# RWKV mixing and a mixture of experts on one core: norm scaling and router parts moved to ScalarE, norm constants to GpSimd, loads and chunk 0 in another order

## The chip, the cores and the metric

The kernel runs on one core of a Trainium2 chip. The metric is the device time of one execution in microseconds, as the median of several runs. The kernel is written as one instruction stream for each engine, with semaphores between them: TensorE (PE) multiplies, VectorE (DVE) and ScalarE (ACT) compute elementwise, GpSimd (POOL) too, and SyncE (SP) issues the transfers.

## The reference

The input x is (2, 1024, 128) in float32: 2 sequences, 1024 tokens, width 128.

```
xn  = layernorm(x) * gamma + beta
k, v, r = xn @ Wk, xn @ Wv, xn @ Wr
kv  = k * v
csum = cumsum over t of kv * sigmoid(decay)^t
wkv = sigmoid(first) * kv + sigmoid(decay) * csum shifted by one token
x   = layernorm(x + (sigmoid(r) * wkv) @ Wo)

hn  = layernorm(x) * ln1_w + ln1_b            # attention over the 2 sequences,
q, k, v = hn @ in_w.T + in_b                  # 16 heads of width 8, causal:
x1  = x + softmax(q k / sqrt(8)) v @ out_w.T + out_b   # sequence 0 sees itself, 1 sees both
hn2 = layernorm(x1) * ln2_w + ln2_b
p   = softmax(hn2 @ router_w.T)               # 8 experts, the 2 best are kept
y   = sum over e of gate_e * (gelu(hn2 @ w1[e]) @ w2[e])     # 128 -> 256 -> 128
out = layernorm(x1 + y)
```

The reference reads the first axis, of length 2, as the axis along which attention runs, and each token as a batch element. So a softmax is over at most two scores, and the kernel writes it with a tanh of their difference.

## The kernel before

Tokens are worked in 8 chunks c of 128 tokens, of both sequences: 256 columns. A chunk passes through these steps, each of them a small function with the chunk as its argument:

- `stats0`, `moments0`, `variance0` (VectorE), `rstd0` (GpSimd, power -0.5), `xn_rows` (VectorE: subtract the mean, multiply by rstd), `turn_xn` (TensorE transposes), `xnT_cols` (ScalarE: gamma and beta), `make_k`, `make_v`, `make_r` (TensorE), `k_copy`, `r_gate` (ScalarE), `kv_product` (VectorE), `wkv_ins` (GpSimd), `scan`, `wkv_sum`, `mix_gated` (VectorE), `make_mix` (TensorE).
- `u_sum`, `stats1`, `moments1`, `variance1` (VectorE), `negate_mean`, `rstd1`, `shifts` (GpSimd), `hn_rows`, `xp_rows` (ScalarE: rows times rstd plus shift), `turn_hn`, `hnT_cols`, `make_qo`, `make_kv`, `q_copy`, `hd_cols`, `qk_product`, `make_score`, `score_tanh`, `pv_product`, `make_att`, `x1_begin`, `x1_end`. `xb_rows` and `res_rows` are GpSimd additions; chunk 0's hn is made by `hn_first` on VectorE.
- `stats2_of`, `moments2_of`, `variance2`, `rstd2`, `hn2_rows` (VectorE), `turn_hn2`, `hn2T_cols`, `high_x` (ScalarE), `low_x` (VectorE), `make_logits`, and the router on 16 columns.
- For each expert e, with k = 8c + e: `up(k)` (6 matmuls with 256 columns: w1 and x are each split in a high and a low part, 3 products), `gelu(k)` on ScalarE, `down(k)` (4 matmul calls, shown as 8), `add(k)` on VectorE, which adds the gated result to `res`. Then `stats3`, `moments3`, `variance3`, `rstd3`, `out_rows`, and the store.

Norms are numbered: 0 makes xn, 1 hn and xp, 2 hn2, 3 the output. Each engine executes its functions in an order written out by hand at the end of its block (lines 312, 430, 617 and 957 onwards); an engine works strictly in this order. So chunks overlap: while the experts of chunk c run on TensorE, the mixing and attention of chunks c+1 and c+2 stand between them in the lists.

Waits that matter: `up(k)` waits for `gelu(k-2)`, `gelu(k)` for `up(k)` and for `down(k-4)` (four buffers of `hid`), `down(k)` for `gelu(k)` and `add(k-2)`, `up(0)` to `up(7)` for `low_w1(0)` to `low_w1(7)` (VectorE, line 705), which wait for `high_w1` (ScalarE, line 349), which waits for w1's transfer (line 200). `keep_busy(n)` and `begin_busy(n)` are n matmul calls of constants whose result nobody reads (line 461; two shown per call). Transfers are issued by SyncE one after the other: x of chunk 0, the four mixing weights, gamma and beta, x of chunk 1, attention and router weights, six columns, `out_b_rows`, w1, x of chunks 2 and 3, w2, x of chunks 4 to 7.

## Time and profile before

| | before |
|---|---|
| median of 3 runs | 167.15 us (167.04 to 167.42) |
| profiled execution: own time | 166.39 us |
| its span, first to last instruction | 164.7 us |
| TensorE busy | 155.4 us (94%) |
| VectorE busy | 132.7 us (81%) |
| ScalarE busy | 81.0 us (49%) |
| GpSimd busy | 49.9 us (30%) |
| variance on VectorE (line 659), 40 of them, mean | 0.21 us |
| negation on GpSimd (line 280), 8 of them, mean | 0.22 us |
| a pair of row scalings on ScalarE (line 328), at 112.52 | 0.88 us |
| waits of TensorE by releaser, all | 7, together 3.3 us, the last ahead of 25.59 us |

The span lies inside the execution; the rest of the time is around it. Busy times of matmuls are modelled and overlap, so the start of one matmul to the start of the next says more than a duration. A matmul in float32 is shown as two, since it passes twice. Line numbers are those of the kernel before.

### The profile page before, as it was taken

The numbers are of one execution on the slowest core, as the hardware profiler recorded it, in microseconds if no ns is written. First come the engines' busy times: TensorE is split into PE (matmuls) and PEld (weight loads), VectorE is DVE, ScalarE is ACT, GpSimd is POOL, SyncE is SP. The second block draws the span as 40 slices with busy tenths as digits, with TensorE's granted clock in tenths as the row PEclk, the third lists the DMA queues.
The fourth block names the chain that finished last, engine by engine and source line by source line (L and its number), as shares of the span: only waits on it lengthen the run. The fifth ranks groups of instructions, "written<-read, shape, count | busy, mean of one in ns | idle before, by whom it ended". The sixth has DMA issues, their size and how long they took to land.

```text
span 164.7 us, 3957 instructions
## 1 busy us (share of the span) xinstructions
PE 155.4 (94%) x1243; PEld 149.4 (91%) x1243; DVE 132.7 (81%) x586; ACT 81.0 (49%) x183; POOL 49.9 (30%) x85
## 2 busy tenths in 40 slices
PE   7898899999999999999999999999999999999960
PEld 7777588999999999999999999999999999999960
DVE  2767889899989889899988798987797988786452
ACT  3240835865483459348542575366626473434210
POOL 6304552342333335035503062307150333101001
...
## 3 DMA queue, kind: packets, MB, share of 16 engines
...
HBM read 3.74 MB, written 1.05 MB: 29 GB/s over the span
## 4 chain that ended last, share of the span: by engine, by line
PE 76%; DVE 8%; SPq 5%; DMA 4%; issue 3%; ACT 1%; POOLq 0%; POOL 0%; DVEq 0%
PE D L613 34%; PE Z L599 8%; PE Z L600 7%; PE Z L601 7%; PE KR L457 5%; DMA w_sb<-in_L_ffn_w 4%; PE AT L457 4%; PE QK L457 3%; PE TV L457 2%; SPq L198 2%; PE Z L590 1%; PE Z L594 1%; PE Z L591 1%; PE AT L454 1%; SPq L189 1%
## 5 line engine op out<-in xcount | busy, mean ns | idle before, releaser
L613 PE MATMUL D<-w_sb,hid 128*128 128x128 f32 x512 | 65.8, 276 | 0.0
L613 PEld LDWEIGHTS D<-w_sb,hid 128*128 128x128 f32 x512 | 61.7, 192 | 0.2
L427 ACT ACTIVATE hid<-Z 128x512 f32<-128x512 f32 x64 | 38.0, 597 | 40.9 <-PE D L613 25.9
L935 DVE SCALAR_TENSOR_TENSOR res<-D,gates,res 128x128 f32<-128x128 f32 x128 | 38.8, 345 | 12.7 <-PE D L613 11.5
L248 POOL TENSOR_TENSOR rstd<-var_eps,neg_half 128x2 f32<-128x2 f32 (+1 forms) x32 | 25.4, 795 | 42.8 <-DVE var_eps L659 42.4
L599 PE MATMUL Z<-x_hi,w_hi 128*128 128x256 f32 x112 | 36.0, 322 | 0.1
L600 PE MATMUL Z<-x_lo,w_hi 128*128 128x256 f32 x112 | 31.5, 281 | 0.0
L601 PE MATMUL Z<-x_hi,w_lo 128*128 128x256 f32 x112 | 31.4, 281 | 0.0
L599 PEld LDWEIGHTS Z<-x_hi,w_hi 128*128 128x128 f32 x112 | 21.2, 189 | 0.9 <-issue 0.3
L600 PEld LDWEIGHTS Z<-x_lo,w_hi 128*128 128x128 f32 x112 | 21.2, 189 | 0.2
L601 PEld LDWEIGHTS Z<-x_hi,w_lo 128*128 128x128 f32 x112 | 21.1, 189 | 0.0
L461 PE MATMUL D<-ones 128*128 128x128 f32 x78 | 12.3, 314 | 1.0 <-POOL ones L213 1.0
L461 PEld LDWEIGHTS D<-ones 128*128 128x128 f32 x78 | 11.4, 227 | 1.0 <-POOL ones L213 1.0
L310 POOL TENSOR_TENSOR res<-xp,x 128x256 f32<-128x256 f32 x8 | 5.8, 730 | 21.3 <-DVE x L823 21.3
L457 PE MATMUL KR<-xnT,mix_wT 128*128 128x256 f32 x32 | 10.4, 407 | 0.0
L280 POOL TENSOR_SCALAR neg_mean<-moments 128x2 f32<-128x2 f32 x8 | 1.8, 224 | 27.7 <-DVE moments L655 27.7
L659 DVE TENSOR_SCALAR var_eps<-moments 128x2 f32<-128x2 f32 x40 | 7.8, 213 | 1.4 <-DVE moments L655 0.3
L304 POOL TENSOR_TENSOR xb<-xp,att_b_rows 128x256 f32<-128x256 f32 x8 | 6.0, 746 | 8.9 <-ACT xp L328 8.9
L295 POOL TENSOR_TENSOR wkv_in<-kv,decay_tab 128x256 f32<-128x256 f32 x7 | 5.3, 758 | 9.5 <-DVE kv L731 9.5
L328 ACT ACTIVATE hn<-u_rows,shift,rstd 128x128 f32<-128x128 f32 x14 | 6.1, 486 | 2.4 <-POOL shift L287 2.4
L328 ACT ACTIVATE xp<-u_rows,shift,rstd 128x128 f32<-128x128 f32 x16 | 6.9, 479 | 0.0
L748 DVE TENSOR_TENSOR_SCAN csum<-ones,csum,wkv_in 128x128 f32<-128x128 f32 x16 | 6.8, 467 | 0.1
...
## 6 DMA issues: line engine op xcount, KB each, us to landing
...
```

What stands on the lines that cost most here:

```text
L248: pool.tensor_tensor(rstd[:, n, c % R, 0:kinds], var_eps[:, n, c % R, 0:kinds], neg_half[:, 0:kinds], ALU.pow).then_inc(ln_rstd[n], 1)
L328: return nc.scalar.activation(dst, src, ACT.Identity, bias=bias, scale=scale)
L427: nc.scalar.activation(hid[:, k % HG, :, :].rearrange("p t n -> p (t n)"), Z[k % 2][:, :], ACT.Gelu).then_inc(hid_set, 1)
L457: return nc.tensor.matmul(dst, wT, src, start=True, stop=True)
L461: nc.tensor.matmul(D[1][:, 0:P], ones[:, :], ones[:, :], start=True, stop=True)
L599: nc.tensor.matmul(z[:, t * N:(t + 1) * N], w1_hi[:, e, f], hi, start=True, stop=False)
L600: nc.tensor.matmul(z[:, t * N:(t + 1) * N], w1_hi[:, e, f], lo, start=False, stop=False)
L601: last = nc.tensor.matmul(z[:, t * N:(t + 1) * N], w1_lo[:, e, f], hi, start=False, stop=True)
L613: last = nc.tensor.matmul(D[k % 2][:, b * P:(b + 1) * P], hid[:, k % HG, t, b * P:(b + 1) * P], w2_sb[:, e, t, :], start=(t == 0), stop=(t ...
L659: return dve.tensor_scalar(var_eps[:, n, c % R, to], moments[:, n, c % R, :, 1], scale, add, ALU.mult, ALU.add)
L748: last = dve.tensor_tensor_scan(csum[:, b, c * TB + 1:(c + 1) * TB + 1], ones[:, 0:TB], wkv_in[:, c % R, b, :], csum[:, b, c * TB:c * TB + ...
L935: last = dve.scalar_tensor_tensor(out=res[:, c, b, :], in0=D[k % 2][:, n * P:(n + 1) * P], scalar=gates[:, c, b, e:e + 1], in1=res[:, c, b ...
```

## The change

- SyncE issues x of chunks 2 and 3 ahead of w1, and `out_b_rows` ahead of the six columns. The last chunk is stored in two halves, the second one issued by ScalarE.
- The scaling of rows for norms 0, 2 and 3 goes from VectorE to ScalarE (`xn_rows`, `hn2_rows`, `out_rows`), in the form rows times rstd plus shift, for all chunks but the first of norms 0 and 2 and the last of norm 3. The variance plus epsilon, the negated mean and the shift of these norms are computed on GpSimd.
- The router: ScalarE halves the logits as it copies them, takes tanh(top - logit) with the row's largest value as bias (this replaces a subtraction on VectorE), copies the two best and makes the denominator.
- Chunk 0: `xnT` and `hn2T` on VectorE; `turn_hn2(0)` transposes twice, into two banks, and `high_x_first` makes `x_hi` from the second one; `wkv_in_first` waits for 3 of 6 steps of the decay table.
- `turn_xn`, `make_v`, `make_k`, `make_r` of chunk 2 stand ahead of `up(0)`; `up` and `down` alternate more; `begin_busy(10)` instead of 7, and fewer `keep_busy`.
- The last `down` is in two halves in two banks, with `add_last`, `stats3_last`, `moments3_last`, `out_last` for each half.

```diff
-            sp.dma_start(w1_sb[:, :, :], w1.rearrange("e h f -> h e f")).then_inc(ld_w1, 16)
             load_x(2, 2, 4)
+            sp.dma_start(w1_sb[:, :, :], w1.rearrange("e h f -> h e f")).then_inc(ld_w1, 16)
...
+            def variance(c, n, scale, add, to=0):
+                return pool.tensor_scalar(var_eps[:, n, c % R, to], moments[:, n, c % R, :, 1], scale, add, ALU.mult, ALU.add)
...
+            def negate(c, n):
+                wait(pool, shift_set[n], c + (1 if n in (1, 3) else 0) - R)
+                pool.tensor_scalar(neg_mean[:, n, c % R], moments[:, n, c % R, :, 0], -1.0, None,
+                                   ALU.mult).then_inc(neg_mean_set[n], 1)
...
+            def shift_one(c, n, count):
+                pool.wait_ge(ln_rstd[n], c + 1)
+                pool.wait_ge(neg_mean_set[n], count)
+                pool.tensor_tensor(shift[:, n, c % R, 0], rstd[:, n, c % R, 0], neg_mean[:, n, c % R],
+                                   ALU.mult).then_inc(shift_set[n], 1)
...
+            def normalize(dst, rows, c, n, done):
+                for b in range(B):
+                    last = affine(dst[:, b, :], rows[:, b, :], rstd[:, n, c % R, 0, b:b + 1], shift[:, n, c % R, 0, b:b + 1])
+                last.then_inc(done, 1)
...
+            def high_x_first():
+                act.wait_ge(hn2_turned_first, 1)
+                affine(x_hi[:, 0, :], D[0][:, 0:N], LN2W, LN2B).then_inc(x_hi_set, 1)
...
+            def route_tanh(c):
+                act.wait_ge(top_set, c + 1)
+                for b in range(B):
+                    last = nc.scalar.activation(l_tanh[:, c, b, :], lg[:, c, b, :], ACT.Tanh, bias=top[:, c, b, 0:1],
+                                                scale=-1.0)
+                last.then_inc(l_tanh_set, 1)
...
+            def store_last():
+                act.wait_ge(last_set, 2)
+                nc.scalar.dma_start(out.rearrange("b (c p) h -> p c b h", p=P)[:, NC - 1, 1],
+                                    res[:, NC - 1, 1, :]).then_inc(stored, 16)
```

TensorE's list, its beginning, one chunk and its end:

```diff
-            begin_busy(7); turn_mix_weights(); turn_xn(0); keep_busy(3); make_v(0); make_k(0); turn_att_weights()
...
-            make_k(1); make_score(0); make_r(1); make_att(0); keep_busy(14); turn_hn2(0); keep_busy(1); make_mix(1)
-            make_logits(0); up(0); up(1); up(2); up(3); turn_xn(2); down(0); turn_hn(1); down(1); make_qo(1)
...
+            begin_busy(10); turn_mix_weights(); turn_xn(0); keep_busy(2); make_k(0); make_v(0); turn_att_weights()
+            make_r(0); turn_rout_weights(); fold_value_out(); keep_busy(5); make_mix(0); fold_att_bias()
+            keep_busy(7); turn_xn(1); keep_busy(1); turn_hn(0); make_k(1); make_v(1); make_qo(0); make_kv(0)
+            keep_busy(1); make_score(0); make_r(1); turn_xn(2); make_att(0); keep_busy(5); make_v(2); keep_busy(2)
+            make_mix(1); turn_hn2(0); make_k(2); make_logits(0); make_r(2); up(0); up(1); turn_xn(3); up(2); up(3)
...
+            down(27); up(32); make_logits(4); down(28); turn_hn(5); up(33); turn_xn(6); down(29); make_qo(5)
+            make_kv(5); make_k(6); up(34); make_score(5); make_v(6); down(30); up(35); make_att(5); down(31)
+            make_r(6); up(36); down(32); up(37); down(33); make_mix(6); turn_hn2(5); up(38); down(34); up(39)
...
+            down(61); up(63); down(62); down_last(0); down_last(1)
```

The beginning of the lists of VectorE, ScalarE and GpSimd after:

```
VectorE
            first_constants(); stats0(0); moments0(0); variance0_first(); sigmoid_negate(); xn_first()
            sigmoid_end(); xnT_first(); decay_begin(); decay_double(1); decay_double(2); stats0(1); kv_product(0)
            wkv_in_first(); scan(0); wkv_sum(0); mix_gated(0); decay_double(3); moments0(1); decay_double(4)
            u_sum(0); stats1(0); moments1(0); variance1_first(); variance1_second(); att_bias_rows()
            decay_double(5); stats0(2); hn_first(); moments0(2); stats0(3); moments0(3); hd_cols(0); qk_product(0)
            kv_product(1); x1_begin(0); stats2_of(0, 0); pv_product(0); moments2_of(0, 0); scan(1); x1_end(0)
            stats2_of(0, 1); moments2_of(0, 1); variance2_first(); wkv_sum(1); mix_gated(1); hn2_first(); low_w1(0)
            u_sum(1); hn2T_first(); stats1(1); low_x(0); moments1(1); low_w1(1); low_w1(2); low_w1(3); kv_product(2)
ScalarE
            mix_weights(); k_copy(0); att_weights(); r_gate(0); rout_weights(); value_out_weights(); xn_rows(1)
            xnT_cols(1); hnT_cols(0); xp_rows(0); q_copy(0); k_copy(1); xn_rows(2); score_tanh(0); high_w1(0)
            high_w1(1); high_w1(2); xnT_cols(2); r_gate(1); high_w1(3); xn_rows(3); high_x_first(); k_copy(2)
            logits_copy(0); r_gate(2); gelu(0); gelu(1); route_tanh(0); hn_rows(1); xp_rows(1); hnT_cols(1)
GpSimd
            variance0(1); rstd0(1); negate_mean0(1); shift0(1); negate_mean1(0); rstd1_first(); rstd1_second()
            shift1(0); variance0(2); rstd0(2); negate_mean0(2); shift0(2); variance0(3); xb_rows(0); rstd0(3)
            wkv_ins(1); negate_mean0(3); shift0(3); res_rows(0); rstd2(0); variance1(1); rstd1(1); negate_mean1(1)
```

## Rows read from the trace of the kernel before

**Rows 1.** By stretch: us; busy PE, PEld, DVE, ACT, POOL; clock; DMA; GB/s

```profile
60.00:100.00 40.00, 40.00 (x335) 39.27 (x334) 35.24 (x167) 22.95 (x54) 13.67 (x21) 1.00 0.02 5
```

**Rows 2.** Timeline of TensorE around the first `up`: start us, us, what

```profile
21.45 3.29 PE L461 MATMUL D<-ones 128*128 128x128 f32 x28
...
26.51 0.36 PE L590 MATMUL Z<-x_hi,w_hi 128*128 128x256 f32 x1
```

**Rows 3.** Timeline of TensorE, its first 11 us

```profile
1.05 3.36 PE L461 MATMUL D<-ones 128*128 128x128 f32 x14 [1.05 <-POOL ones L213]
5.07 1.08 PE L454 MATMUL Z<-ident,mix_w 128*128 128x128 f32 x4 [0.66 <-DMA mix_w<-in_L_attn_Wo]
...
8.51 1.06 PE L457 MATMUL KR<-xnT,mix_wT 128*128 128x256 f32 x2
...
10.40 0.70 PE L457 MATMUL KR<-xnT,mix_wT 128*128 128x256 f32 x2
```

**Rows 4.** Timeline of VectorE, chunk 0: kv, mixed, hn, x1_end, hn2

```profile
10.01 0.43 DVE L731 TENSOR_TENSOR kv<-TV,k_cols 128x256 f32<-128x256 f32 x1 [1.23 <-ACT k_cols L362]
...
12.62 0.43 DVE L764 SCALAR_TENSOR_TENSOR mixed<-r_tanh,wkv 128x256 f32<-128x256 f32 x1
...
16.36 0.60 DVE L664 TENSOR_SCALAR hn<-u_rows,moments,rstd 128x128 f32<-128x128 f32 x2 [0.39 <-POOL rstd L248]
...
21.72 0.29 DVE L823 SCALAR_TENSOR_TENSOR x<-QK,x 128x128 f32<-128x128 f32 x1
...
24.02 0.60 DVE L664 TENSOR_SCALAR hn<-x,moments,rstd 128x128 f32<-128x128 f32 x2 [0.15 <-POOL rstd L248]
```

**Rows 5.** Timeline of GpSimd, `res_rows(0)` and `rstd2(0)`

```profile
22.35 0.72 POOL L310 TENSOR_TENSOR res<-xp,x 128x256 f32<-128x256 f32 x1
23.24 0.74 POOL L248 TENSOR_TENSOR rstd<-var_eps,neg_half 128x2 f32<-128x2 f32 x1 [0.17 <-DVE var_eps L659]
```

**Rows 6.** The chain that ended last: start us, us, what

```profile
9.34 7.21 DMA w_sb<-in_L_ffn_w
...
29.91 0.22 PE TV L454 x2
...
33.05 0.43 PE TV L457 x2
```

**Rows 7.** Timeline of all engines, the tail

```profile
159.24 0.61 DVE L935 SCALAR_TENSOR_TENSOR res<-D,gates,res 128x128 f32<-128x128 f32 x2 [0.35 <-PE D L613]
...
161.07 0.70 POOL L248 TENSOR_TENSOR rstd<-var_eps,neg_half 128x2 f32<-128x2 f32 x1 [10.72 <-DVE var_eps L659]
...
162.43 0.37 SPq L207 DMA_DIRECT2D out<-res  x1
```

**Rows 8.** Groups by form: count, busy us, mean ns, idle before

```profile
L248 POOL TENSOR_TENSOR rstd<-var_eps,neg_half 128x2 f32<-128x2 f32 x25 | 18.1, 724 | 37.5 <-DVE var_eps L659 37.3
L248 POOL TENSOR_TENSOR rstd<-var_eps,neg_half 128x4 f32<-128x4 f32 x7 | 7.4, 1052 | 5.3 <-DVE var_eps L659 5.1
L328 ACT ACTIVATE hn<-u_rows,shift,rstd 128x128 f32<-128x128 f32 x14 | 6.1, 486 | 2.4 <-POOL shift L287 2.4
L664 DVE TENSOR_SCALAR xn<-x_rows,moments,rstd 128x128 f32<-128x128 f32 x16 | 5.6, 390 | 0.0
L280 POOL TENSOR_SCALAR neg_mean<-moments 128x2 f32<-128x2 f32 x8 | 1.8, 224 | 27.7 <-DVE moments L655 27.7
```

**Rows 9.** Timeline of TensorE: double `up` at 121, alternating at 138

```profile
121.16 0.39 PE L599 MATMUL Z<-x_hi,w_hi 128*128 128x256 f32 x1
...
122.06 0.39 PE L599 MATMUL Z<-x_hi,w_hi 128*128 128x256 f32 x1
...
138.66 0.37 PE L599 MATMUL Z<-x_hi,w_hi 128*128 128x256 f32 x1
...
139.45 1.05 PE L613 MATMUL D<-w_sb,hid 128*128 128x128 f32 x8
140.26 0.36 PE L599 MATMUL Z<-x_hi,w_hi 128*128 128x256 f32 x1
```

567 lines of the change are left out of this document (323 added, 244 removed).

## The prediction

> **What bounds the kernel now.** I read the profile in five steps. The table of stretches comes first: from 60 to 100 us TensorE is busy all 40 of 40 us, at its higher clock level, while VectorE is at 88%, ScalarE at 57% and GpSimd at 34% [rows 1]. The table of the waiting times of TensorE (not shown as rows) names no wait after the first FFN matmul at 26.51 [rows 2]. So from there to the last matmul, near 159, the kernel costs what TensorE's queue holds. Only three things shorten it: an earlier `up(0)`, less work behind `up(0)`, or a shorter tail after the last matmul. An engine that is not TensorE counts only where TensorE's in-order queue waits for it.
>
> Second, TensorE's first 11 us. 14 matmuls of two constants take 3.36 us, 0.24 each; a pair over 256 columns takes 1.06 us at 8.51 and 0.70 us at 10.40 [rows 3]. The granted clock is printed as 1.00 throughout, but the durations say that the array runs at 1.2 GHz until about 10 and at 2.4 GHz after it. Before the rise the engine had worked from 1.05, stood still for 0.66 us ahead of 5.07 for the weights, and worked again.
>
> Third, the chain of chunk 0 on VectorE: the product `kv` starts at 10.01 (I call this moment K), `mixed` at 12.62 (K+2.6), `hn` at 16.36 (K+6.35), `x1_end` at 21.72 (K+11.7), `hn2` at 24.02 (K+14.0) [rows 4]. `up(0)` is at K+16.5 [rows 2]. While this runs, TensorE fills its time with dummy matmuls, 28 in one place [rows 2].
>
> Fourth, who makes that chain wait: GpSimd does `res_rows(0)` for 0.72 us first and `rstd2(0)` from 23.24 [rows 5]. The expert weights w1 are issued at 9.34 and take 7.21 us [rows 6].
>
> Fifth, the tail: last add at 159.24 (0.61 us for two halves), `rstd` on GpSimd at 161.07, the store issued at 162.43 [rows 7].
>
> **The change, part by part.** All times are sums of rows; I add 0.04 to 0.15 us for each handover between engines, as in the gaps of [rows 4, 5].
>
> *Until K.* `begin_busy` goes from 7 to 10: 20 dummies at 0.23 us end at 5.65, past the 5.07 at which the weights were there [rows 3], so `turn_mix_weights` starts some 0.6 late. Behind it, `keep_busy` is one shorter, `make_k(0)` precedes `make_v(0)`, and `xnT` of chunk 0 is made by VectorE beside ScalarE's copy of `mix_wT` instead of behind it. At the low clock: weights turned 6.75, xn turned 7.2, xnT 7.7, dummies out of the way 7.9, k made near 9.0, v near 9.8, K = 9.9: a gain of 0.1. If the clock rises sooner because the hole ahead of 5.07 is filled, each of the two 1.06 us pairs shrinks towards 0.70 [rows 3] and the turns with them: K = 9.0, a gain of 1.0. I take half way, 0.55, since the trace shows a rise after unbroken work but not what a filled hole does.
> The Trainium skill ("TensorE: Matmul & The Clock Gate", part 1) says that the slow clock is the default and that activity releases it. By it the gain would be the 1.0, with the fallback of 0.1 if the moment of the rise does not move; nothing else here hangs on it.
>
> *K to `up(0)`.* Up to `mixed` nothing changes (K+2.6). `make_mix(0)` goes ahead of the folded bias, but `u_sum(0)` finds VectorE busy with `decay_double(3)`, `moments0(1)`, `decay_double(4)`, so it stays at K+3.95. `hn_first` has `att_bias_rows`, `decay_double(5)` (0.49) and `stats0(2)` ahead of it: 0.25 late, K+6.6. `make_k(1)` and `make_v(1)`, 0.43 each [rows 6], stand ahead of `make_qo(0)`: q at K+8.75, `qk` K+9.5 (before, `qk` at the same moment), so the 0.25 vanishes in waiting that was there. ScalarE now has `xn_rows(2)` (0.86 for two halves [rows 8]) ahead of `score_tanh(0)`: +0.1. GpSimd now carries `variance0(2)`, `rstd0(2)`, negation, shift, `variance0(3)`, `rstd0(3)` ahead of `wkv_ins(1)`: 3 x 0.22 to 0.25, 2 x 0.72 and one shift [rows 8], so `wkv_in(1)` is ready at K+11.75. `scan(1)` (0.86) has been put ahead of `x1_end(0)`: it runs from K+11.85 and `x1_end` from K+12.65, which is 0.95 later than before. `res_rows(0)`, `rstd2(0)` still follow in that order, but `wkv_sum(1)` and `mix_gated(1)` fill the wait: hn2 ends at K+15.25, 0.65 later than before.
> From there: before, 1.9 us to `up(0)` (turn, `hn2T`, copy to `x_hi`, one behind the other). After, two turns into two banks, `x_hi` by ScalarE and `hn2T` by VectorE side by side; but `low_w1(0)` and `u_sum(1)` come before `hn2T` on VectorE, and in TensorE's queue `make_k(2)` (which waits for `u_sum(1)`), `make_logits(0)` and `make_r(2)` (which waits for `k_copy(2)` on ScalarE) stand ahead of `up(0)`: 0.8 + 0.57 + 0.4 + 0.45 = 2.25 us. `up(0)` is at K+17.5, 0.95 later relative to K. With K 0.55 sooner: **+0.4 us**. Bounds: -0.05 (K 1.0 sooner) and +0.85; if GpSimd is quick enough for the scan to cost nothing, 0.5 less.
>
> *What is behind `up(0)`.* `turn_xn(2)`, `make_v(2)`, `make_k(2)`, `make_r(2)` now stand ahead of it, where before there were dummies: 0.22 + 3 x 0.43 = **-1.5 us** [rows 6]. Chunk 1's part was ahead of `up(0)` already. This works only since rows of chunks 2 and 3 no longer queue behind w1; the loads of x need two issues of 0.47 us, so w1 lands near 17.5 to 18 instead of 16.6 [rows 6]. Its first reader, `high_w1(0)`, has been put behind `score_tanh(0)` at K+10.7 = 20, so that delay is covered by 2 us. Without this cover it would go onto `up(0)` whole.
>
> *Order of the FFN.* The same 64 `up` and 64 `down` (the last in two halves), but interleaved. I counted neighbours in both queues: `up` directly behind `up` 18 times before, 6 after; `down` behind `down` 13 and 5. Starts of neighbours: two `up` in a row 0.90 us each time the second one has to wait, 121.16 to 122.06; alternating 0.79 and 0.81, 138.66 to 140.26 [rows 9]. But other double `up`s start 0.79 apart too. So 12 fewer times between 0 and 0.11 us: 0 to 1.3, I take **-0.7 us**. The mean of the 18 spacings is 0.83, and the stream of before, 132.4 us, is 3.3 us over the sum of the smallest spacings (64 x 1.60 + 26.7), so such small waits are there to be had.
>
> *Norms moved.* 21 pairs of row scalings (xn, hn2, out) go from VectorE (0.60 a pair where nothing disturbs it [rows 4]) to ScalarE (0.49 each, 0.86 to 0.88 a pair as they overlap) [rows 8]. With 36 variances (0.21 each, from the table ahead), and the router's subtraction, copy and denominator, VectorE loses about 27 of 132.7 us; ScalarE gains about 22 on 81.0 (three tanh, copy and denominator parts included), and GpSimd 36 variances, 21 negations and 21 shifts at 0.2 [rows 8], 17 us on 49.9. None comes near TensorE. I cost it at nothing; the cover is the room in TensorE's queue. The tightest place of a steady chunk, by the lists, is from `make_att(c)` to `turn_hn2(c)`: the queue now holds three `down`, two `up`, one r and one mix: 5.05 us. The chain needs x1_end 0.5, `res_rows` 0.8, variance and negation 0.5, rstd 0.8, shift 0.3 [rows 5, 8], `hn2_rows` 0.95: about 3.95. The room left is 1.1 us. Before, the same chain had no negation, no shift and a 0.6 us scaling. The second place, `make_mix` to `turn_hn`, has 5.65 us of queue against 4.5 with the 1.05 us rstd [rows 8].
> The rows give 0.60 us a pair on VectorE and 0.86 on ScalarE. The Trainium skill ("ScalarE: Activation LUTs", rules for kernel authors) says to do multiplications and additions on VectorE, not on ScalarE. By that rule the moves are a loss of some 5 us of engine time; by the rows it is a loss only if ScalarE gets onto TensorE's path, which is the slower rival.
>
> *Tail.* `add_last(1)` handles half a chunk after the last matmul: 0.3 less than the 0.61 [rows 7]. The variance is now on GpSimd: +0.05 to 0.1. The store is in two halves, the second issued by ScalarE at about the time of before; ScalarE issues no DMA in this trace, I take SyncE's 0.37 [rows 7]. **-0.2 us**, between -0.5 and +0.3.
>
> **Sum.** +0.4 - 1.5 - 0.7 - 0.2 = -2.0 us. The profiled execution had a span of 164.7 and its own time of 166.39, 0.76 below the median of 167.15; I apply the difference to the median: **165.15 us**.
>
> **Rivals.** A change under 0.2%, 0.33 us, can't be told from none here.
> *Half the gain is given back (2 in 10).* The order brings nothing, the clock rises when it did (K -0.1), and a few waits of 0.1 to 0.2 us come in where ScalarE's queue has a pair of 0.86 us ahead of a `gelu`. A `gelu(k)` waits for `down(k-4)`, which now stands right behind `up(k)`; one more `down` and `up` (1.6 us) is all there is before `up(k+2)`, against 0.7 for `gelu`. For: three more such pairs in each chunk. Against: in the list of calls the pairs stand beside `gelu`s whose `down` is later anyway. Sum: +0.85 - 1.5 + 0.5 - 0.2 = -0.4 to -1, so 166.2 to 166.8.
> *Slower: the hn2 chain gets onto the path (1 in 10).* If queues on GpSimd and ScalarE hold the chain up more than the 1.1 us of room, TensorE stands in front of `turn_hn2` in each of chunks 2 to 7. It cancels the 2.0 us at 0.33 us a chunk, which is 1.45 us of queueing: one rstd and one pair of scalings ahead of it. At 2 us of queueing, it is 6 x 0.9 - 2.0 = +3.4: 170.5. For: GpSimd's queue now has four norms' small operations in order. Against: its busy share grows only to some 40%.
> *Larger gain (1.5 in 10).* The rise of the clock moves (K -1.0) and half of the 3.3 us of small waits go: -0.05 - 1.5 - 1.7 - 0.3 = -3.5: 163.6.
> *The forecast holds (5.5 in 10)*, within 164.4 to 165.9.
>
> **Range and chances.** Leaving out 2 in 10 (the worse part of the slower rival, the far end of the larger gain, some of the half gain's top) gives 163.7 to 166.9. Faster by more than 0.2%: 0.83; within: 0.06; slower: 0.11.
>
> **What the profile after would show.** `up(0)` between 26.5 and 27.4, and k and v of chunk 2 ahead of it. K between 9.0 and 9.9; durations of TensorE's pairs tell when the clock rose. TensorE from `up(0)` to its last matmul about 130.2 us instead of 132.45. No wait of TensorE above 0.3 us before `turn_hn2`. VectorE near 106 us, ScalarE 103, GpSimd 67. From last matmul to the end 5.2 to 5.5. What would make me wrong: waits of TensorE for ScalarE's hn2 or hnT, `high_w1` waiting for w1 after 20 us, or `up(0)` later than 28.

## The result and the profile after

The changed kernel takes **162.0 us** (median of 4 runs, 161.56 to 162.35) against 167.09 us of the kernel before on the same chip (4 runs, 166.96 to 167.42). The ratio is 0.969, with a 95% interval of 0.966 to 0.973: 5.1 us less, where 2.0 were forecast, and below the range's lower end of 163.7.

The profiled execution took 162.35 us, with a span of 160.6. The profiled one of before took 166.39 with a span of 164.7. So the two traces differ by 4.1 us, and the medians by 1.0 more: the profiled execution of before lies 0.7 under its median, the one of after 0.35 over its own. The further 1.0 us is therefore not in any difference between these two traces, and the section on why comes back to it.

I cut each span at two moments, the start of `up(0)` and the end of the last `down`, both from the timeline of TensorE:

| us | before | after | difference | forecast |
|---|---|---|---|---|
| start to `up(0)` | 26.51 | 26.05 | -0.46 | +0.4 |
| `up(0)` to the end of the last `down` (the stream) | 132.69 | 129.69 | -3.00 | -2.2 |
| last `down` to the end (the tail) | 5.5 | 4.9 | -0.6 | -0.2 |

Within the front, `kv` of chunk 0 (the moment K) is at 8.98 instead of 10.01 and `up(0)` at K+17.07 instead of K+16.50. The stream is the robust number: in four traces of kernels with the lists of before behind `up(0)` it is 132.66 to 132.69 us, and in six with those of after 129.67 to 129.69. The front varies from run to run by over a microsecond: K lies between 8.14 and 9.34 in the thirteen traces with the changed kernel's beginning, and at 8.75, 10.01 and 10.02 in those of the kernel before with 7 dummies asked for.

TensorE's first 10 us after, in answer to [rows 3]: start, us, engine, line, operation, tiles.

```profile
1.05 4.63 PE L597 MATMUL D<-ones 128*128 128x128 f32 x20 [1.05 <-POOL ones L222]
...
7.77 0.67 PE L593 MATMUL KR<-xnT,mix_wT 128*128 128x256 f32 x2 [0.18 <-DVE xnT L890]
```

The pair over 256 columns costs 0.67 us at 7.77, where it cost 1.06 at 8.51 before. So the array had its higher level (2.4 GHz) from about 7 on, in place of 10.

VectorE's chunk 0 after, in answer to [rows 4]:

```profile
8.98 0.42 DVE L897 TENSOR_TENSOR kv<-TV,k_cols 128x256 f32<-128x256 f32 x1 [0.20 <-PE TV L593]
...
11.60 0.43 DVE L930 SCALAR_TENSOR_TENSOR mixed<-r_tanh,wkv 128x256 f32<-128x256 f32 x1
...
15.26 0.58 DVE L825 TENSOR_SCALAR hn<-u_rows,moments,rstd 128x128 f32<-128x128 f32 x2
...
20.29 0.86 DVE L914 TENSOR_TENSOR_SCAN csum<-ones,csum,wkv_in 128x128 f32<-128x128 f32 x2 [0.26 <-POOL wkv_in L371]
21.07 0.27 DVE L992 SCALAR_TENSOR_TENSOR x<-QK,x 128x128 f32<-128x128 f32 x1
...
23.15 0.60 DVE L825 TENSOR_SCALAR hn<-x,moments,rstd 128x128 f32<-128x128 f32 x2
```

`mixed` at K+2.6 stands where it was forecast, and `hn` at K+6.3 is 0.3 us sooner than the K+6.6 of the forecast. `scan(1)` does stand ahead of `x1_end(0)` and waits for GpSimd, but 0.26 us only; `hn2` starts at K+14.2, 0.2 later than before and not 0.65.

GpSimd and TensorE ahead of `up(0)`, in answer to [rows 5] and [rows 2]:

```profile
19.53 0.73 POOL L371 TENSOR_TENSOR wkv_in<-kv,decay_tab 128x256 f32<-128x256 f32 x1
```

```profile
25.22 0.58 PE L593 MATMUL AT<-rout_wT,hn2T 128*128 128x8 f32 x4
25.70 0.70 PE L593 MATMUL KR<-xnT,mix_wT 128*128 128x256 f32 x2
26.05 0.47 PE L739 MATMUL Z<-x_hi,w_hi 128*128 128x256 f32 x1
```

k, the logits and r of chunk 2 stand between the turn and `up(0)`: from the start of `hn2` to `up(0)` there are 2.90 us, against 2.49 before.

The variances, now on GpSimd, in answer to [rows 8] (count | busy us, mean ns | idle before), and the stretch from 60 to 100 us, in answer to [rows 1]:

```profile
L293 POOL TENSOR_SCALAR var_eps<-moments 128x2 f32<-128x2 f32 x36 | 7.1, 198 | 37.5 <-DVE moments L816 26.6 <-DVE moments L1099 8.7
```

```profile
60.00:100.00 40.00, 40.00 (x337) 39.54 (x335) 30.29 (x128) 27.84 (x73) 15.09 (x38) 1.00 0.04 12
```

VectorE is busy 76% of this stretch instead of 88%, ScalarE 70% instead of 57%, GpSimd 38% instead of 34%. TensorE shows 40.00 of 40 both times. That figure was full before and is full now, and yet the stream is 3 us shorter: it does not show what was saved.

The tail, in answer to [rows 7]:

```profile
155.53 0.35 DVE L1087 SCALAR_TENSOR_TENSOR res<-D,gates,res 128x128 f32<-128x128 f32 x1
155.80 0.34 DVE L1087 SCALAR_TENSOR_TENSOR res<-TV,gates,res 128x128 f32<-128x128 f32 x1
...
157.25 0.70 POOL L259 TENSOR_TENSOR rstd<-var_eps,neg_half 128x2 f32<-128x2 f32 x1
...
158.61 0.37 ACTq L558 DMA_DIRECT2D out<-res  x1
```

Measured from the end of the last `down`, the last add begins at +0.06 instead of +0.04, but with one half to do instead of two; `rstd` begins at +1.5 instead of +1.9, and the last store is issued at +2.9 instead of +3.2. From that issue to the end there are 2.0 us instead of 2.3; each store now moves half the bytes.

### The profile page after: what moved, and what is told of

It reads as the page before. It is cut to its first block, busy times and chain, and to the rows that moved or that the text cites. A ratio compares the mean times of both kernels' runs of the same rounds, so it can differ in the third digit from the quotient of the medians.

```text
span 160.6 us, 4030 instructions
## 1 busy us (share of the span) xinstructions
PE 152.4 (95%) x1233; PEld 147.8 (92%) x1233; DVE 113.5 (71%) x486; ACT 98.5 (61%) x247; POOL 64.8 (40%) x163
## 4 chain that ended last, share of the span: by engine, by line
PE 87%; DVE 5%; POOL 3%; issue 2%; POOLq 1%; DVEq 0%
PE D L762 35%; PE Z L748 8%; PE Z L750 8%; PE Z L749 8%; PE KR L593 7%; PE AT L593 5%; PE QK L593 3%; PE D L597 3%; PE TV L593 2%; PE Z L739 1%; PE Z L740 1%; PE Z L743 1%; PE AT L590 1%; POOL rstd L259 1%; DVE csum L914 1%
## 5 line engine op out<-in xcount | busy, mean ns | idle before, releaser
L1078 DVE SCALAR_TENSOR_TENSOR res<-D,gates,res 128x128 f32<-128x128 f32 x126 | 38.3, 345 | 20.7 <-PE D L762 19.3
L748 PE MATMUL Z<-x_hi,w_hi 128*128 128x256 f32 x112 | 36.7, 328 | 0.0
L293 POOL TENSOR_SCALAR var_eps<-moments 128x2 f32<-128x2 f32 x36 | 7.1, 198 | 37.5 <-DVE moments L816 26.6
L597 PE MATMUL D<-ones 128*128 128x128 f32 x66 | 11.1, 326 | 1.0 <-POOL ones L222 1.0
L371 POOL TENSOR_TENSOR wkv_in<-kv,decay_tab 128x256 f32<-128x256 f32 x7 | 5.2, 739 | 16.4 <-DVE kv L897 16.4
L321 POOL TENSOR_SCALAR neg_mean<-moments 128x2 f32<-128x2 f32 x29 | 6.5, 226 | 12.5 <-DVE moments L816 12.0
L597 PEld LDWEIGHTS D<-ones 128*128 128x128 f32 x66 | 10.4, 240 | 1.1 <-POOL ones L222 1.0
L593 PE MATMUL KR<-xnT,mix_wT 128*128 128x256 f32 x32 | 9.8, 388 | 0.3 <-DVE xnT L890 0.2
L414 ACT ACTIVATE hn<-x,shift,rstd 128x128 f32<-128x128 f32 x14 | 6.1, 486 | 4.1 <-POOL shift L353 4.1
L414 ACT ACTIVATE xn<-x_rows,shift,rstd 128x128 f32<-128x128 f32 x14 | 6.1, 486 | 3.2 <-POOL shift L353 3.2
```

Of the source, the lines that this page charges most:

```text
L293: return pool.tensor_scalar(var_eps[:, n, c % R, to], moments[:, n, c % R, :, 1], scale, add, ALU.mult, ALU.add)
L414: return nc.scalar.activation(dst, src, ACT.Identity, bias=bias, scale=scale)
L593: return nc.tensor.matmul(dst, wT, src, start=True, stop=True)
L597: nc.tensor.matmul(D[1][:, 0:P], ones[:, :], ones[:, :], start=True, stop=True)
L748: nc.tensor.matmul(z[:, t * N:(t + 1) * N], w1_hi[:, e, f], hi, start=True, stop=False)
L1078: last = dve.scalar_tensor_tensor(out=res[:, c, b, :], in0=D[k % 2][:, b * P:(b + 1) * P], scalar=gates[:, c, b, e:e + 1], in1=res[:, c, b ...
```

## Experiments

Each ratio is to the kernel before, run on the same chip.

**Tail alone.** The changed kernel with the old tail.

```diff
-            down(61); up(63); down(62); down_last(0); down_last(1)
+            down(61); up(63); down(62); down(63)
...
-            add_last(0); add_last(1); stats3_last(0); stats3_last(1); moments3_last(0); ...
+            add(63); stats3(7); moments3(7); out_last()
```

> The changed kernel with the end of before: down(63) and add(63) whole, stats3, moments3 and scaling of chunk 7 for both halves at once, one store by SyncE. The variance stays on GpSimd. The prediction priced the new tail at 0.2 us: 162.2. The two traces put 5.74 us behind the start-to-start end of TensorE's stream before and 5.0 after, so the rival says 0.6 to 0.8 us: 162.6 to 162.8.

Measured: 162.47 us (162.27 to 163.07), 0.973 [0.970, 0.976], tail 5.58 us against 4.86. The new tail is worth 0.7 us in the trace and 0.5 in the medians. The forecast's 0.2 was too small. The trace of this kernel shows where the difference lies:

```profile
155.15 0.61 DVE L1078 SCALAR_TENSOR_TENSOR res<-D,gates,res 128x128 f32<-128x128 f32 x2 [0.34 <-PE D L762]
...
157.07 0.70 POOL L259 TENSOR_TENSOR rstd<-var_eps,neg_half 128x2 f32<-128x2 f32 x1
...
158.43 0.37 SPq L216 DMA_DIRECT2D out<-res  x1
```

The last `down` ends at 155.12. VectorE has both halves of the add to do behind it, 0.61 us, and `rstd` begins at +1.95, as before the change; in the changed kernel one half is added while TensorE works on the other, and it begins at +1.5. From the last store's issue to the end there are 2.3 us, against 2.0 for the later of two halves.

**What holds chunk 0 of before.** Four kernels made from the one before, and two from the one after.

```diff
-            begin_busy(7); turn_mix_weights(); turn_xn(0); keep_busy(3); make_v(0); make_k(0); turn_att_weights()
+            begin_busy(10); turn_mix_weights(); turn_xn(0); keep_busy(3); make_v(0); make_k(0); turn_att_weights()
```

> The kernel before with begin_busy(10) in place of begin_busy(7), nothing else. Theory (the filled hole raises TensorE's clock sooner, near 7 instead of 10 us): chunk 0's chain starts about 1.0 us sooner as in the changed kernel (kv at 8.98 against 10.01), less what stands behind it, so 0.5 to 1.2 us faster than before. Rival (the moment of the rise belongs to the run, not to the dummies; three more dummies only hold up the transposes by 0.6 us): same or up to 0.6 us slower.

Measured: 166.84 us, 1.000 [0.998, 1.003]: nothing. The trace shows where a sooner K is lost. It is of an execution of 167.62 us, 0.8 over the median, so it shows more loss than most. K came 1.3 us sooner, at 8.71, and then TensorE stood before the folded bias:

```profile
13.52 0.46 PE L457 MATMUL Z<-att_wT,cols 128*128 128x128 f32 x2 [3.00 <-DMA out_b_rows<-in_L_ffn_out_proj_b]
...
14.03 0.85 PE L457 MATMUL KR<-mix_wT,mixed 128*128 128x128 f32 x4
14.68 3.38 PE L461 MATMUL D<-ones 128*128 128x128 f32 x16
```

`mixed` was ready at 11.7, but `make_mix(0)` stands behind `fold_att_bias` in TensorE's queue, and that waits 3.00 us for the load of `out_b_rows`, the last of the small ones. Moreover 16 dummies then take 3.38 us, 0.21 each, which is the lower level of the clock (1.2 GHz); in [rows 2] 28 of them take 3.29, 0.12 each. In this run the clock had been up from about 5 and fell back behind the 3 us of standing: the granted clock is 1.00 between 5 and 12.5 us, 0.85 from there to 15 and 0.56 from 15 to 18. The sooner K was lost twice.

That a sooner K brings nothing shows in another trace too, of a kernel that differs from the one before only in its stream (the one with nine triples made to alternate, below). It has the 7 dummies and the hole of before, and yet its clock was up at 5.16, so its K is at 8.75:

```profile
5.16 0.63 PE L454 MATMUL Z<-ident,mix_w 128*128 128x128 f32 x4 [0.76 <-DMA mix_w<-in_L_attn_Wo]
...
8.75 0.41 DVE L731 TENSOR_TENSOR kv<-TV,k_cols 128x256 f32<-128x256 f32 x1
...
13.01 0.46 PE L457 MATMUL Z<-att_wT,cols 128*128 128x128 f32 x2 [2.38 <-DMA out_b_rows<-in_L_ffn_out_proj_b]
...
26.70 0.36 PE L590 MATMUL Z<-x_hi,w_hi 128*128 128x256 f32 x1
```

With the same lists up to there, K came 1.26 us sooner than in [rows 4] and `up(0)` 0.19 us later than in [rows 2]. So in the kernel before `up(0)` did not hang on K.

```diff
-            turn_rout_weights(); make_r(0); fold_value_out(); keep_busy(4); fold_att_bias(); keep_busy(1)
-            make_mix(0); keep_busy(8); turn_xn(1); ...
+            turn_rout_weights(); make_r(0); fold_value_out(); keep_busy(5); make_mix(0); fold_att_bias()
+            keep_busy(8); turn_xn(1); ...
```

> The kernel before with fold_att_bias() behind make_mix(0) in TensorE's queue and att_bias_rows() behind variance1(0) on VectorE; begin_busy(7) stays. Theory (make_mix(0) stands behind the bias, which waits for the last column and out_b_rows to land at 12.7 to 13.5 us, and this pins chunk 0): 0.3 to 0.8 us faster than before, 166.2 to 166.7, more in runs in which the clock rises early. Rival (the bias costs nothing since mixed is ready at 13.05 only): same.

Measured: 167.09 us, 1.001 [0.999, 1.003]: nothing either. (On VectorE `att_bias_rows()` moved with it, behind `variance1(0)`.)

> The same with begin_busy(10). Theory (early clock and released bias pay only together, each alone meets the other's wait): make_mix(0) near 12.1 instead of 13.3, 1.0 to 1.5 us faster than before, 165.5 to 166. Rival (the rest of chunk 0, which waits for w1 and the rows of chunks 2 and 3 near 17 to 18 us, takes the gain back): 166.4 to 167.

Measured, with both edits: 166.78 us, 1.000 [0.998, 1.001]. `hn` is at 15.03 now, 1.3 sooner than in [rows 4], yet `up(0)` is at 26.6. The next gate shows on ScalarE:

```profile
16.66 0.62 ACT L349 CAST w_hi<-w_sb 128x512 fp32r<-128x512 f32 x1 [6.66 <-DMA w_sb<-in_L_ffn_w]
17.18 0.56 ACT L328 ACTIVATE xnT<-TV,cols 128x256 f32<-128x256 f32 x1
17.64 0.55 ACT L328 ACTIVATE hnT<-QK,cols 128x256 f32<-128x256 f32 x1
```

`high_w1(0)` waits until 16.66 for the expert weights, whose transfer of 7.21 us is in [rows 6], and `xnT_cols(1)` and `hnT_cols(0)`, whose inputs TensorE had turned by 15.9 and 16.4, queue behind it. So chunk 0 of before was held by three things one behind the other: the clock, the bias, the weights' cast. The release of the first, the second, or both only uncovers the next.

```diff
-            high_w1(0); xnT_cols(1); hnT_cols(0); xp_rows(0); q_copy(0); high_w1(1); k_copy(1); score_tanh(0)
-            high_w1(2); r_gate(1); high_w1(3); ...
+            xnT_cols(1); hnT_cols(0); xp_rows(0); q_copy(0); k_copy(1); score_tanh(0); high_w1(0); r_gate(1)
+            high_w1(1); high_w1(2); high_w1(3); ...
```

> The kernel before with begin_busy(10), the bias behind make_mix(0), and now also the rows of chunks 2 and 3 issued ahead of w1, high_w1(0) behind score_tanh(0), and low_w1(0) to low_w1(4) behind scan(1). Theory (chunk 0 was pinned one behind the other: clock, bias, then w1 and the rows landing near 17 to 18; all must be released): hn near 15.0, hn2 near 22.6, up(0) near 25.2 instead of 26.5 to 27.8, the stream 132.7 unchanged: 165.3 to 165.9 us. Rival (chunk 0 is bound by its engines as the prediction had it): 166.5 to 167.

Measured, with all three (and `low_w1` moved to match, x of chunks 2 and 3 ahead of w1): 165.6 us (165.5 to 166.12, 8 runs), 0.993 [0.991, 0.995], that is 1.3 us less. `up(0)` is at 25.69; the stream is 0.5 us longer, which was not expected, perhaps since casts now fall into it. The third release is two edits, the cast and the order of the loads; neither was tried without the other, nor without the first two releases.

```diff
-            make_r(0); turn_rout_weights(); fold_value_out(); keep_busy(5); make_mix(0); fold_att_bias()
+            make_r(0); turn_rout_weights(); fold_value_out(); keep_busy(5); fold_att_bias(); make_mix(0)
```

> The changed kernel with fold_att_bias() ahead of make_mix(0) and out_b_rows issued behind the six columns again. Theory: make_mix(0) is pinned to the landing of out_b_rows, near 12.8 to 13.5 instead of 12.08, all behind it 0.8 to 1.5 us later: 162.8 to 163.5. Rival (rows of chunks 2 and 3 no longer collide with it and it lands in time): 162.0 to 162.3.

Measured: the bias put back ahead of `make_mix(0)` in the changed kernel, `out_b_rows` loaded behind the six columns: 162.6 us (162.57 to 162.62), 0.974 [0.973, 0.976], 0.6 us given back; `up(0)` is at K+17.7 instead of K+17.1.

```profile
12.15 0.46 PE L593 MATMUL Z<-att_wT,cols 128*128 128x128 f32 x2 [0.95 <-DMA out_b_rows<-in_L_ffn_out_proj_b]
```

```diff
-            load_x(2, 2, 4)
             sp.dma_start(w1_sb[:, :, :], w1.rearrange("e h f -> h e f")).then_inc(ld_w1, 16)
+            load_x(2, 2, 4)
```

> The changed kernel with w1 issued ahead of the rows of chunks 2 and 3 again. Theory (the loads' order is what the new chunk 0 rests on): the rows land near 17.9 as before, stats0(2) stands on VectorE ahead of hn_first, which was ready at 15.26, so the chain and the whole stream come 2.5 to 3 us later: 164.5 to 165. Rival (the loads share the engines and the rows land early enough anyway): no more than 0.5 us.

Measured: 163.57 us (163.18 to 164.04), 0.980 [0.977, 0.984], 1.6 us given back, less than the 2.5 to 3 expected; `up(0)` is at K+18.1, which is 1.0 us of it, and the rest is not in this trace. The rows of chunk 2 land late behind w1, and `stats0(2)`, which reads them, stands in VectorE's queue ahead of `hn_first`:

```profile
15.75 0.49 DVE L810 BATCH_NORM_STATS2 stats<-x_rows 128x6 f32<-128x128 f32 x2 [0.98 <-DMA x_rows<-in_L_attn_x]
16.15 0.59 DVE L825 TENSOR_SCALAR hn<-u_rows,moments,rstd 128x128 f32<-128x128 f32 x2
```

**Fewer dummies at the start of the changed kernel**, 7 and 9 in place of 10.

```diff
-            begin_busy(10); turn_mix_weights(); turn_xn(0); ...
+            begin_busy(7); turn_mix_weights(); turn_xn(0); ...
```

> The changed kernel with begin_busy(7) in place of begin_busy(10). Theory of the filled hole: the clock rises near 10 again, kv starts near 9.9, the whole stream behind it 0.9 to 1.1 us later: 162.9 to 163.1 us. Rival (the rise belongs to the run): weights are turned 0.4 us sooner and nothing else moves: 161.6 to 162.0.

Measured with 7: 162.82 us, 0.974 [0.971, 0.977]; five runs stand at 162.7 to 162.9 and one at 161.56. With 9:

> The changed kernel with 9 in place of 8 dummy products ahead of the data at the start. Theory (the clock rises earlier in more of the runs and nothing is late for it): 161.5 to 162.0 us. Rival (the rise is already early enough, one product more delays the first transposition by 0.1 to 0.4 us): 162.0 to 162.4.

Measured: 161.84 us (161.49 to 161.96, 5 runs), 0.968 [0.966, 0.971]. (The expectation speaks of 9 in place of 8; the edit is 9 in place of 10.) It can't be told from the changed kernel with 10. The first turn shows the price of the hole, with 7 and with 9 dummies:

```profile
5.30 1.09 PE L590 MATMUL Z<-ident,mix_w 128*128 128x128 f32 x4 [0.90 <-DMA mix_w<-in_L_attn_Wo]
...
7.62 1.18 PE L593 MATMUL KR<-xnT,mix_wT 128*128 128x256 f32 x2
```

```profile
5.99 0.38 PE L590 MATMUL TV<-ident,xn 128*128 128x128 f32 x2
```

With the 0.90 us hole the pair costs 1.18 at 7.62 (lower level), without it the turn of `xn` at 5.99 already costs 0.38 instead of 0.63. But the hole does not decide alone: the trace at 5.16 above has a hole of 0.76 us and the higher level right behind it. Over all traces, the first pair of 256 columns costs 0.67 us in each of the fifteen with 18 or 20 dummies, and in one of the four with 14; the other three show 1.06, 1.06 and 1.18. So filling the hole goes with an early clock, and its price by the medians is 0.8 us (162.82 against 162.0).

**Chunk 2's products behind `up(0)` again.**

```diff
-            keep_busy(1); make_score(0); make_r(1); turn_xn(2); make_att(0); keep_busy(5); make_v(2); keep_busy(2)
-            make_mix(1); turn_hn2(0); make_k(2); make_logits(0); make_r(2); up(0); up(1); turn_xn(3); ...
+            keep_busy(1); make_score(0); make_r(1); turn_xn(2); make_att(0); keep_busy(5); keep_busy(4)
+            make_mix(1); turn_hn2(0); make_logits(0); up(0); make_v(2); make_k(2); up(1); make_r(2); ...
```

> The changed kernel with make_v(2), make_k(2) and make_r(2) behind up(0) and up(1), dummies in the place of make_v(2). Theory (work moved into the gap ahead of up(0) pays its own length): the stream takes 1.3 us more (131.0) and up(0) comes 0.6 to 0.9 sooner, since k and r stood ahead of it; 162.4 to 162.7 in all. Rival (the gap ahead of up(0) is as long without them): up(0) where it was, 163.3.

Measured: 162.44 us (2 runs), 0.973 [0.969, 0.978]. The stream is 130.94 us, 1.25 longer: the three products are worth 1.25 of the 1.3 that their rows give (3 x 0.43). `up(0)` comes at K+16.7 instead of K+17.1, so 0.4 of it is paid ahead of `up(0)`, where 0.6 to 0.9 was expected. `turn_xn(2)` stayed where the change put it.

**Order of `up` and `down`.** The changed kernel with nine of its sequences up, down, up, down made up, up, down, down, in TensorE's list alone.

```diff
-            make_r(5); up(28); down(24); up(29); down(25); turn_hn2(4); make_mix(5); up(30); down(26); up(31)
+            make_r(5); up(28); up(29); down(24); down(25); turn_hn2(4); make_mix(5); up(30); up(31); down(26)
```

> The changed kernel with nine triples up, down, up of chunks 2 to 6 turned into up, up, down, so that up stands directly behind up 15 times instead of 6 (18 in the kernel before) and down behind down 14 times instead of 5. Theory of the prediction (an up behind an up costs 0 to 0.11 us more): 0.3 to 1.0 us slower, 162.3 to 163.0. Rival (the small waits came from VectorE's adds and scalings, not from the order): no change, 161.8 to 162.1.

Measured: 163.66 us (163.3 to 163.78), 0.980 [0.979, 0.982]; the stream is 131.14 us, 1.45 longer, the front the same. This is more than the 0.3 to 1.0 us expected. The kernel before, with nine triples made to alternate:

> The kernel before with nine triples up, up, down of the channel groups made up, down, up, everything else as it was; up behind up falls from 18 to 12 places, down behind down from 13 to 10. Theory (the order is worth 0.16 us for each of the nine by itself): the stretch from up(0) to the end of the last down falls from 132.7 to about 131.2 us, the median from 166.9 to about 165.5. Rival (the order can be used only with the leaner VectorE of the changed kernel, because hn2 and the rotated buffers then come late): the stretch stays at 132.5 or more, 166.9 within 0.3, and TensorE shows a wait for VectorE or ScalarE that the kernel before has not.

Measured: 166.1 us (165.91 to 166.88, 10 runs), 0.994 [0.992, 0.996]; the stream is 132.03 us, 0.66 shorter, between what the expectation and its rival said.

Both are nine swaps of an `up` with a `down`, but they do not touch as many neighbours. In the changed kernel they make 9 more places where `up` stands directly behind `up` and 9 more where `down` stands behind `down`, 18 in all: 1.45 / 18 = 0.08 us each. In the kernel before they remove 6 and 3, since several of its `down`s had another function between them: 0.66 / 9 = 0.07 us each. Counted so, the order has nearly the same price in both kernels. Three of those nine swaps stand in the last chunk, where no attention follows; by place they were not taken apart. Where it goes can be seen at one place of the first of these kernels. The timeline of TensorE and VectorE at chunk 6 of the changed kernel:

```profile
99.22 0.47 PE L748 MATMUL Z<-x_hi,w_hi 128*128 128x256 f32 x1
...
100.12 1.06 PE L762 MATMUL D<-w_sb,hid 128*128 128x128 f32 x8
...
101.21 0.61 DVE L1078 SCALAR_TENSOR_TENSOR res<-D,gates,res 128x128 f32<-128x128 f32 x2 [0.21 <-PE D L762]
101.72 1.06 PE L762 MATMUL D<-w_sb,hid 128*128 128x128 f32 x8
101.74 0.42 DVE L930 SCALAR_TENSOR_TENSOR mixed<-r_tanh,wkv 128x256 f32<-128x256 f32 x1
...
102.62 0.61 PE L593 MATMUL KR<-mix_wT,mixed 128*128 128x128 f32 x4
```

and of the one with doubled ups:

```profile
99.82 0.47 PE L748 MATMUL Z<-x_hi,w_hi 128*128 128x256 f32 x1
...
100.72 0.29 PE L748 MATMUL Z<-x_hi,w_hi 128*128 128x256 f32 x1
...
101.44 1.95 PE L762 MATMUL D<-w_sb,hid 128*128 128x128 f32 x16
...
102.54 0.61 DVE L1078 SCALAR_TENSOR_TENSOR res<-D,gates,res 128x128 f32<-128x128 f32 x2 [0.93 <-PE D L762]
103.06 0.42 DVE L930 SCALAR_TENSOR_TENSOR mixed<-r_tanh,wkv 128x256 f32<-128x256 f32 x1
...
103.53 0.71 PE L593 MATMUL KR<-mix_wT,mixed 128*128 128x128 f32 x4
```

Here the second `up` costs nothing: the first takes 0.90 to the next instruction whether that is an `up` (100.72) or, in the changed kernel, a `down` (100.12, from an `up` at 99.22). What costs is that the first `down` of the two is later. Its `add` stands in VectorE's queue ahead of `mix_gated`, VectorE waits 0.93 us for it instead of 0.21, `mixed` starts 0.7 us later relative to the `up` (3.24 instead of 2.52), and TensorE begins the product of `mixed` 3.71 us after the first `up` instead of 3.40. This 0.3 us has no row in the table of waiting times: the modelled durations of the matmuls ahead of it run nearly up to the next one.

**Scalings back on VectorE.** In the changed kernel, all three (xn from chunk 4, hn2 from chunk 2, out 0 to 6), in places of my choice:

```diff
+            def hn2_rows(c):
+                wait(dve, hn2_turned, c + 1 - R)
+                normalize(hn2[:, c % R], x1[:, c % R], c, 2, hn2_set)
...
-            soft_inverse(2); gates_of(2); scan(4); wkv_sum(4); add(16); mix_gated(4); stats3(1); ...
+            soft_inverse(2); gates_of(2); scan(4); wkv_sum(4); add(16); out_rows(0); mix_gated(4); hn2_rows(3); stats3(1); ...
```

> The changed kernel with the scaling of rows of xn from chunk 4, hn2 from chunk 2 and the output of chunks 0 to 6 back on VectorE. Theory (the order alone makes the stream 1.5 us cheaper, the engine of the scaling nothing): 129.5 to 130.0 us from up(0) to the last matmul's end, as in the changed kernel (129.69), 161.8 to 162.4 in all. Rival (a less busy VectorE is part of it): the stream takes 0.5 to 1.5 us more.

Measured: 165.16 us (164.69 to 165.38), 0.989 [0.986, 0.993]; the stream is 132.92 us, 3.2 longer, twice the most that the rival allowed. Two waits are plain in its trace, both before `turn_hn2`, 1.8 us together; this is one of them:

```profile
69.10 0.42 DVE L939 SCALAR_TENSOR_TENSOR mixed<-r_tanh,wkv 128x256 f32<-128x256 f32 x1
69.44 0.60 DVE L823 TENSOR_SCALAR hn<-x,moments,rstd 128x128 f32<-128x128 f32 x2
...
70.09 0.44 PE L588 MATMUL AT<-ident,hn 128*128 128x128 f32 x2 [0.99 <-DVE hn L823]
```

So a part may be the place that I gave them. One kind at a time, in TensorE's order of the changed kernel:

> The changed kernel with the scaling of the output rows 0 to 6 back on VectorE (seven instructions of about 0.34 us more there), nothing else moved. Theory (the engine of the scaling costs TensorE nothing by itself): stream 129.7 to 130.0 us, median 162.0 to 162.4. Rival (VectorE is so full that each of them delays the next hn or hn2): stream 130.5 to 131, 163 to 163.5.

Measured, output alone: 162.77 us (2 runs), 0.974 [0.970, 0.979]; the stream is 130.52 us, 0.83 longer.

> The changed kernel with the scaling of the second norm's rows (chunks 2 to 7) back on VectorE, nothing else moved. Theory (what the earlier run that put all three scalings back lost came from hn falling behind other VectorE work, not from this one): stream 129.7 to 130.2 us. Rival (this one delays hn or hn2 of the next chunk, TensorE waits for VectorE at the attention's products): stream 131 to 132, 163.5 to 164.5.

Measured, second norm alone: 163.03 us (2 runs), 0.976 [0.971, 0.980]; the stream is 130.72 us, 1.03 longer. For the output it was as the rival said, and for the second norm the stream lies between the two, nearer to the rival. Then the second norm's scaling 1.2 us sooner in VectorE's queue (the edit against the run just told):

```diff
-            ... scan(5); wkv_sum(5); add(24); mix_gated(5); hn2_rows(4); ...
+            ... scan(5); hn2_rows(4); wkv_sum(5); add(24); mix_gated(5); ...
```

> The kernel with the second norm's scaling back on VectorE, where it stood behind scan, wkv_sum, one add and mix_gated of the next chunk and TensorE's stream was 130.72 us, now with the scaling of chunks 3 to 6 directly behind scan, 1.2 us sooner. Theory (the loss is VectorE's queue at this place, whatever stands first): hn2 is no longer waited for at its turn, but wkv, mixed come 0.6 us later and the product of mixed stands 0.1 us behind that turn, so the wait moves there; stream 130.3 to 130.9 us, median 162.6 to 163.1. Rival (only the place in the queue was bad, VectorE has the room): stream 129.7 to 130.0, 162.0 to 162.3.

Measured: 162.59 us (2 runs), 0.976 [0.973, 0.978]; the stream is 130.74 us, unchanged. The wait has moved:

```profile
100.34 0.60 DVE L824 TENSOR_SCALAR hn<-x,moments,rstd 128x128 f32<-128x128 f32 x2 [0.80 <-POOL rstd L259]
...
101.61 1.13 PE L761 MATMUL D<-w_sb,hid 128*128 128x128 f32 x8 [0.28 <-DVE res L1088]
...
102.29 0.41 DVE L940 SCALAR_TENSOR_TENSOR mixed<-r_tanh,wkv 128x256 f32<-128x256 f32 x1
...
102.76 0.71 PE L592 MATMUL KR<-mix_wT,mixed 128*128 128x128 f32 x4
```

`hn2` is early enough, and now a `down` waits 0.28 us for the add that frees its bank, and `mixed` is late. In this chunk the new place is too early as well: VectorE itself stood 0.80 us until GpSimd's `rstd` was there, and only then did the add and `mixed` follow. So both places cost 1.0 us. That VectorE has no room for 0.6 us anywhere between `scan` and `mix_gated` is likely but not shown, as no place between the two was tried. The Trainium skill ("Perfetto Trace Analysis", section "Optimizing Scalar/DVE Operations") says that where VectorE is saturated, moving some of its work to ScalarE may make sense. In the lists of the changed kernel these traces agree: a pair takes 0.86 us on ScalarE against 0.60 on VectorE, and having one kind there is still worth 0.8 to 1.0 us.

**A try at `up(0)` sooner.** The changed kernel with `rstd2(0)` ahead of `res_rows(0)` on GpSimd, `x1_end(0)` ahead of `scan(1)`, `hn2T` sooner, and `make_mix(1)`, `make_k(2)` and `make_r(2)` behind.

```diff
-            wkv_ins(1); negate_mean0(3); shift0(3); res_rows(0); rstd2(0); variance1(1); ...
+            wkv_ins(1); negate_mean0(3); shift0(3); rstd2(0); res_rows(0); variance1(1); ...
```

> The changed kernel with rstd2(0) ahead of res_rows(0) on GpSimd, x1_end(0) ahead of scan(1) and hn2_first ahead of wkv_sum(1) and mix_gated(1) on VectorE, and up(0) ahead of make_mix(1), make_k(2), make_r(2). hn2 0.7 us sooner, up(0) 1.4 to 1.6 sooner, make_mix(1), k and r of chunk 2 (1.3 us) behind it: 0.1 to 0.6 us faster, 161.4 to 161.9, if nothing waits for the later moments1(1); rival: turn_hn(1) then waits for it and gives 0.5 us back: 162.0 to 162.4.

Measured: 164.44 us (163.81 to 164.78), 0.985 [0.982, 0.988], 2.4 us slower than the changed kernel where 0.1 to 0.6 faster was expected. `up(0)` is at 24.84. Of the 1.2 us that this is sooner, 0.7 are the clock's, since K is at 8.25 in this trace; from K to `up(0)` there are 16.6 us instead of 17.1, so 0.5 were won, not the expected 1.4 to 1.6. The stream is 132.95, 3.3 longer. A sooner `up(0)` is worth little if what follows is not ready; which of the moved functions cost most was not taken apart.

```profile
21.93 1.00 DVE L825 TENSOR_SCALAR hn<-x,moments,rstd 128x128 f32<-128x128 f32 x2 [0.16 <-POOL rstd L259]
```

```profile
21.87 0.72 POOL L386 TENSOR_TENSOR res<-xp,x 128x256 f32<-128x256 f32 x1
```

Even the scaling itself paid: started beside GpSimd's `res_rows`, the two halves took 1.00 us instead of 0.60.

The trace of the kernel before has four such pairs, each beside GpSimd's product `wkv_in`; this is one:

```profile
49.66 1.00 DVE L664 TENSOR_SCALAR xn<-x_rows,moments,rstd 128x128 f32<-128x128 f32 x2
```

```profile
49.83 0.76 POOL L295 TENSOR_TENSOR wkv_in<-kv,decay_tab 128x256 f32<-128x256 f32 x1 [1.43 <-DVE kv L731]
```

So some of what the kernel before paid for its scalings on VectorE was this.

## Why the prediction was wrong

Its sum was +0.4 - 1.5 - 0.7 + 0 - 0.2. The sign and the place of most of it were right. Three of its steps missed: the front, which it priced as a loss, the order, which it priced at half, and the tail. Whether the zero for the norms missed too stays open.

**Until K and K to `up(0)`: +0.4 forecast, -0.46 between the traces.** K is at 8.98, as the better of the two ends said, where the sum took half way. The step that failed is the second one, "`up(0)` is at K+17.5, 0.95 later relative to K". It failed in two ways. The first is a size: `up(0)` is at K+17.1, since `wkv_in(1)` was ready 0.5 us sooner than my sum of GpSimd's queue, so the scan made `x1_end` 0.4 us later and not 0.95.

The second is the frame. The step took `up(0)` of the kernel before as K+16.5 and let it move with K. That fits the changed kernel: in nine traces with its order up to there K lies between 8.21 and 9.34, and `up(0)` between K+17.06 and K+17.10. It does not fit the kernel before, where a K of 10.01 gave 26.51 and one of 8.75 gave 26.70. So the trace of before happened to have a late K and, of the five traces with its loads and its order but for the bias, the earliest `up(0)` (26.51 to 27.81); the difference to it hides a part of the gain. By the medians this is larger. A time less the 1.7 us around the span, the stream and the tail puts `up(0)` of an ordinary execution near 27.2 before (167.09) and 25.7 after (162.0). That is an estimate, as those executions have a span but no timeline; it makes the front's gain 1.5 us, and holds the 1.0 us by which the medians differ more than the traces.

What the release consists of is shown in part: clock alone, bias alone and both together give nothing (1.000, 1.001, 1.000), with the cast of w1 and the order of the loads changed too they give 1.3 us, and putting back in the changed kernel the late bias, the late rows or the 7 dummies gives back 0.6, 1.6 and 0.8. I had seen w1's landing only as a cost of the change, covered by 2 us. I had not seen that before it was a gate itself, on which `xnT_cols(1)` and `hnT_cols(0)` stood: the row of ScalarE's cast that waits for w1 was in the trace of before, and I did not follow ScalarE's queue behind it.

**What is behind `up(0)`: -1.5 forecast, -1.25 measured** by putting v, k and r of chunk 2 back. Three times 0.43 is 1.3, so the price holds. The fourth part, 0.22 for `turn_xn(2)`, was not tried by itself.

**Order: -0.7 forecast, 1.45 given back when most of it is undone.** The price was hung on the wrong pair. The prediction counted 12 `up`s that no longer stand behind an `up` and gave the `down`s no price, though it had counted them too. In the experiments a doubled `up` costs nothing at the place looked at; what costs is the `down` that comes later by it, which makes its `add` late, and with it what stands behind the `add` in VectorE's queue. The change takes `up` behind `up` from 18 to 6 and `down` behind `down` from 13 to 6 (the prediction's 5 leaves out the last one). These are 19 neighbours, which at the 0.07 to 0.08 us of the two experiments is an estimate of 1.4 to 1.5 us, twice the forecast.

**Norms moved: 0 forecast, and open.** The stream lost 3.0 us. 1.25 are the moved products, 0.22 at most the moved turn, and by the estimate 1.4 to 1.5 the order. That leaves 0 to 0.3 us for everything that left VectorE; if the order is given only the 0.66 us that nine swaps measured in the kernel before, 0.9 to 1.1. Putting the scalings back costs 0.83 and 1.03 one kind at a time, and all three 3.2, of which 1.8 are two waits that my placing may have made. The undone parts sum to more than 3.0, because in each case the other lists stay fitted to the changed kernel. So the experiments show what the scalings cost on VectorE in the changed lists, and not what moving them is worth in the kernel before. The variances and the router's parts, which were never put back, are in the same sum.

The step behind the order's miss was the first of the method: the table of waiting times names no wait of TensorE behind `up(0)`, so only TensorE's queue counts. The table does not show gaps of 0.1 to 0.3 us between modelled matmuls, and about 1.5 us of what the stream lost were in such gaps. The prediction even counted "3.3 us over the sum of the smallest spacings", and then gave half of them to a rival with 1.5 chances in 10. That rival, the larger gain, came nearest, with 163.6 against 162.0.

**Tail: -0.2 forecast, -0.6 in the trace.** The step that mis-sized it took the second store to be issued "at about the time of before". It is issued 0.4 us sooner behind the last `down`, and the end follows 0.3 us sooner behind the issue; the store is half as large.

What did not happen: no wait for w1 after 20 us, no wait for ScalarE's hn2 in the steady chunks. VectorE's busy time fell by 19 us to 113.5 (by 27 to 106 forecast, where its own rows give 21 x 0.60 + 36 x 0.21 = 20 and the rest was the router), ScalarE's is 98.5 (103), GpSimd's 64.8 (67).
